# One reduction moved past a step of the recurrence on VectorE, and a two-element step size moved from VectorE to GpSimd

**Trace summary.** The page is one execution under the profiler, slowest core; times in us unless marked ns, Lnnn a source line. Parts: engine busy times, 40 slices in busy tenths (PEclk is TensorE's granted clock), DMA queues, the critical chain, the costliest instruction groups (busy, mean ns, idle before and its releaser), DMA issues.

```text
span 382.2 us, 16724 instructions
## 1 busy us (share of the span) xinstructions
PE 366.8 (96%) x5880; PEld 328.1 (86%) x5970; DVE 336.8 (88%) x1299; ACT 269.9 (71%) x721; POOL 221.9 (58%) x693
## 2 busy tenths in 40 slices
PE   7999999999999999999999999999999999999985
PEld 3888888999998989899999998999999989998643
DVE  5788999999998999899989999999999989977985
ACT  3868677777777777677777776777777767766664
POOL 3246556666766666666666666666666666754420
PEclk9999999999999999999999999999999999999999
DMA  7911132134222344342243433331333332310241
GB/s 250 398 57 44 43 71 56 20 84 87 65 65 57 72 85 85 88 84 68 69 51 71 84 87 86 85 81 34 75 69 86 84 86 59 57 41 19 45 83 42
DMA packets 51924, 30.31 MB, mean 79 GB/s; under 512 B 34305, under 2 KB 50817, under 8 KB 51457
## 3 DMA queue, kind: packets, MB, share of 16 engines
q1 hardware_dynamic: 50976, 27.93, 30.2%
q10 hardware_dynamic: 864, 1.31, 1.0%
HBM read 17.17 MB, written 4.19 MB: 56 GB/s over the span
## 4 chain that ended last, share of the span: by engine, by line
PE 84%; DVE 6%; issue 4%; ACT 2%; POOL 2%; DMA 1%; another core or an unknown queue 0%; DVEq 0%; SPq 0%; POOLq 0%; ACTq 0%
PE z_bank L1251 27%; PE z_bank L1303 15%; PE front L1283 8%; PE front L1296 7%; PE z_bank L1337 7%; PE down_bank L1428 7%; PE u_bank L1382 5%; PE g_bank L1382 3%; PE front L1348 2%; PE g_bank L1367 1%; PE g_bank L1360 1%; DMA ctx_in<-ctx_t 1%; ACT state L453 1%; DVE ret L856 1%; POOL kept_lo L247 1%
## 5 line engine op out<-in xcount | busy, mean ns | idle before, releaser
L239 POOL TENSOR_TENSOR kept<-state,scaled_gate 128x32 f32<-128x32 f32 x215 | 56.5, 263 | 99.9 <-ACT state L453 97.6
L453 ACT ACTIVATE state<-z_bank 128x32 f32<-128x32 f32 x256 | 50.5, 197 | 81.7 <-PE z_bank L1251 76.0
L1251 PEld LDWEIGHTS z_bank<-kept_hi,a_part 128*128 128x128 f16 x2040 | 84.1, 96 | 20.0 <-ACT z_bank L512 5.7
L1251 PE MATMUL z_bank<-kept_lo,a_part 128*128 128x16 f16 x2040 | 90.3, 170 | 1.2 <-POOL kept_lo L247 0.6
L1251 PE MATMUL z_bank<-kept_hi,a_part 128*128 128x16 f16 x2040 | 89.2, 170 | 1.9 <-ACT z_bank L512 0.2
L1251 PEld LDWEIGHTS z_bank<-kept_lo,a_part 128*128 128x128 f16 x2040 | 68.8, 96 | 5.9 <-POOL kept_lo L247 1.9
L804 DVE TENSOR_TENSOR kept_hi<-state,scaled_gate 128x32 f16<-128x32 f32 x255 | 49.3, 193 | 22.9 <-ACT state L453 18.2
L247 POOL TENSOR_TENSOR kept_lo<-kept,kept_hi 128x32 f16<-128x32 f32 x215 | 53.1, 247 | 22.9 <-DVE kept_hi L804 8.3
L1428 PE MATMUL down_bank<-w_q,hq_t 128*128 128x256 bf16 x256 | 55.6, 270 | 0.6 <-ACT hq_t L566 0.5
L529 ACT ACTIVATE silu<-g_bank,gu_step 128x512 f32<-128x512 f32 x64 | 44.0, 687 | 13.7 <-remote 12.1
L942 DVE TENSOR_TENSOR h<-silu,u_bank 128x256 f32<-128x256 f32 x120 | 49.6, 415 | 0.5 <-issue 0.3
(11 more groups left out here) (112 smaller groups left out, 747.4 us busy)
## 6 DMA issues: line engine op xcount, KB each, us to landing
x_in<-x SPq DMA_DIRECT2D x32, 128.0 KB, 2.5
ctx_in<-ctx_t SPq DMA_DIRECT2D x32, 128.0 KB, 3.0
x_res<-x SPq DMA_DIRECT2D x32, 128.0 KB, 2.6
out<-x_out SPq DMA_DIRECT2D x32, 128.0 KB, 1.7
w_f<-w_gate SPq DMA_DIRECT2D x1, 1024.0 KB, 8.5
w_f<-w_up SPq DMA_DIRECT2D x1, 1024.0 KB, 9.8
w_f<-w_down SPq DMA_DIRECT2D x1, 1024.0 KB, 11.0
hq_t<-hq SPq DMA_TRANSPOSE x30, 3.5
```

The costliest lines, as they stand in the source:

```text
L239: ops.tensor_tensor(kept[:, :, :], state_before(eng, tile, s), scaled_gate[tile % 2][:, :, s, :], ALU.mult).then_inc(kept_done[s], 1)
L453: nc.scalar.activation(state[tile % 2][:, :, s, :], z[tile % 2][:, :, s, :], ACT.Tanh, scale=z_scale).then_inc(state_done[s], 1)
L1251: last = nc.tensor.matmul(z[tile % 2][:, n, s, :], a_part[part][:, k, n * P:(n + 1) * P], kept_part[:, k, :], start=False, stop=True, skip ...
```

**Old kernel.**

| | before |
|---|---|
| time, median of 3 runs | 385.09 us |
| the profiled execution: its time / its span | 384.02 us / 382.2 us |
| TensorE matmul busy | 366.8 us (96%) |
| VectorE busy | 336.8 us (88%) |
| ScalarE busy | 269.9 us (71%) |
| GpSimd busy | 221.9 us (58%) |
| granted TensorE clock, all 40 slices | 9 (full speed) |
| share of the chain that ended last | PE 84%, DVE 6%, issue 4%, ACT 2%, POOL 2% |

**Computes.**

```python
# attention-like recurrence, 256 steps, batch 16, 256 features
r = decay * r + kt * vt
inp = (qt * r) @ Wi.T + bi
gate = sigmoid(inp @ Wg.T + bg)
blended = gate * state + (1.0 - gate) * inp
state = tanh(blended @ A.T + inp @ Bm.T)
out = state @ Wo.T + bo
...
# feed-forward part, on y = layernorm(x + out); act_quant takes max|.| of each row
g = silu(act_quant(y) @ weight_quant(w_gate).T)
h = g * (act_quant(y) @ weight_quant(w_up).T)
x = x + act_quant(h) @ weight_quant(w_down).T
```

**Modification.** VectorE's loop makes the fourth partial maximum (quarter 3) after quarter 2, behind `kept_high(p, 0)`; it stood ahead of it. `gate_up_step(p - 2)` leaves VectorE's loop and is written on GpSimd, behind `kept_low(p - 1, 7)` and ahead of `variance(p + 2, 1)`. The four calls of `gate_up_step` in the written-out end stay on VectorE, at their places.

```diff
+        def gate_up_step(eng, ops, tile):
+            if not active(tile):
+                return
+            if tile == 0:
+                eng.wait_ge(w_meaned, 2)
+            after(eng, y_step_done, tile)
+            after(eng, silu_done[1], tile - 2)
+            after(eng, h_scale_done, tile - 2)
+            ops.tensor_scalar(gu_step[tile % 2][:, :], w_mean[:, 0:2], y_step[:, :], None,
+                                    ALU.mult).then_inc(gu_step_done, 1)
...
                 kept_full(pool, nc.gpsimd, p - 1, 7)
                 kept_low(pool, nc.gpsimd, p - 1, 7)
+                gate_up_step(pool, nc.gpsimd, p - 2)
                 if p != 0:
                     variance(p + 2, 1)
                     turned_mean(p + 2)
...
                     norm_mean(p + 2, 1)
                     carry_over(p + 2)
                     clamp_z(p)
-                    max_quarter(p - 3, 3)
                     kept_high(p, 0)
                     kept_here(p, 0)
                     prepare(p, 0)
                     max_quarter(p - 3, 2)
-                    gate_up_step(p - 2)
+                    max_quarter(p - 3, 3)
                     h_largest(p - 3)
                     scan(p + 2)
                     kept_high(p, 1)
...
-            gate_up_step(28)
+            gate_up_step(dve, nc.vector, 28)
```

More of the change, by code:

```diff
@@ L921, in y_rounded @@
                                         ALU.add).then_inc(y_round_done, 1)
[L923 to L932, removed]
             def up_quarter(tile, q):
@@ L1172, in _ @@
             kept_high(31, 1)
-            gate_up_step(29)
+            gate_up_step(dve, nc.vector, 29)
             max_quarter(28, 3)
@@ L1200, in _ @@
             max_quarter(29, 0)
-            gate_up_step(30)
+            gate_up_step(dve, nc.vector, 30)
             up_quarter(29, 3)
@@ L1220, in _ @@
             y_rounded(dve, 31)
-            gate_up_step(31)
+            gate_up_step(dve, nc.vector, 31)
             up_half(30, 0)
```

**After the run.** Slower: a run takes 0.72% more time than it did.

The changed kernel takes 388.63 us, the median of 5 runs (388.15 to 389.07), against 385.17 us for the kernel before (5 runs, 385.01 to 386.02). The ratio is 1.0072, 95% interval 1.0037 to 1.0107: slower by 1.4 to 4.1 us, most likely 2.8 us. The profiled execution of the changed kernel took 388.15 us with a span of 385.7 us at full clock.

What follows compares the result with a forecast made beforehand. Bound by TensorE's stream and, nearly level, the ring of one step. A small gain at kept of step 0 in some phases against 0.3 us lost gave no change, 385.0 us; range 383.5 to 386.6 us.

Steps and rivals of the forecast that it cites:

- only the start of a step's products counts: TensorE, 96% busy, makes 84% of the chain; only moving the start of a step's products matters, in 27 phases.
- kept_hi of step 0 could start 0.08 us sooner: Ahead of step 0: kept_hi could start 0.08 us sooner, reaching TensorE only if GpSimd's kept, 0.14 us after the state, moves.
- VectorE would have about 0.18 us more between the two kept_hi: Between steps 0 and 1: about 0.18 us more; less the 0.08 gained, kept_hi of step 1 starts 0.10 us later.
- its 0.33 us maximum: Between steps 0 and 1: the moved maximum of 0.41 us, some 0.33 not overlapped, while gu_step's 0.22 us leaves VectorE.
- 0.09 us of slack ahead of TensorE: Step 1: kept_lo ends 0.14 us before TensorE takes it, 0.09 after the semaphore; the delay left is about 0.01 us a phase.
- The way to slower that the prediction named: Nothing gained ahead of step 0; 0.18 less 0.09 us lost in each of 27 phases, 2.4 us; chance of slower 0.26.
- about 6 us are taken from VectorE and come off no path: VectorE over the whole kernel: 6 us of its work removed, shortening no path.
- GpSimd's new operation fits its idle time: On GpSimd: the new operation, about 0.2 us, fits the 0.39 us of idle time before kept of step 0.

Runs made afterwards that it cites:

- the scan last: The changed kernel with VectorE's order quarter 2, quarter 3, kept_hi of step 1, joined maximum, scan; 397.54 us, run once.

**Why the prediction was wrong.**

The main cause of the measured 388.63 us is this: the maximum that was moved between kept_hi of steps 0 and 1 makes VectorE's 0.76 us scan end 0.25 us later against the recurrence, and step 1 of the recurrence hangs on that scan's end. The interval from the state of step 0 to that of step 1 grew from 1.50 to 1.64 us in the median of 27 phases. With the reduction's move alone it grew to 1.77 us and the kernel took 392.63 us; with gu_step on GpSimd alone it stayed at 1.50 us and the kernel took 384.16 us, ratio 0.9998. Two more orders leave kept_hi of step 1 free to start 0.22 to 0.23 us behind its state: with the scan ahead of it, ended before the step's GpSimd work, the interval was 1.50 us again; with the scan right behind it, beside that work, it was 1.64 us. Both kernels were slower than the changed one all the same, 390.46 and 392.62 us, as their next interval grew from 1.31 to 1.51 and 1.42 us.

Point by point:

- *That only the start of a step's products counts, and that the change acts between the state of step 7 and the products of step 1:* right. The other intervals are unchanged in the median.
- *That kept_hi of step 0 could start 0.08 us sooner and that this would bring nothing, as GpSimd's kept comes 0.14 us behind the state:* GpSimd's part was right to the hundredth (203.99 against the state's end at 203.85). But kept_hi started 0.09 us behind the state's end, not 0.03, so only about 0.02 us of the 0.08 were gained.
- *That VectorE would have about 0.18 us more between the two kept_hi, and kept_hi of step 1 would start 0.10 us later:* this term failed. The time between the two kept_hi grew by 0.27 us (1.53 to 1.80), and kept_hi of step 1 started 0.25 us later against the state of step 7. From the start of the quarter behind kept_hi of step 0 to the joined maximum it took 0.62 us before and 0.88 us after (204.05 to 204.93), 0.26 us more. The prediction took, net, 0.15 us off its 0.33 us maximum for the missing gu_step; 0.07 us came off. Gu_step had run in a gap: the joined maximum starts 0.20 us behind the end of the last quarter with it (202.42 to 202.62) and 0.14 us without it (204.79 to 204.93), and without it and without the reorder it still started 0.62 us behind the last quarter's start, with 0.21 us idle.
- *That 0.09 us of slack ahead of TensorE would swallow the 0.10 us:* the slack was of about that size. Kept_lo started 0.22 us later against the state of step 7 and its products 0.14 us later, which puts the slack at 0.08 us. It was set against a delay less than half of the real one. The way to slower that the prediction named, 387.5 us, was of this kind, with 0.09 us a phase where 0.14 were measured.
- *That about 6 us are taken from VectorE and come off no path:* in the old order they came off no path (ratio 0.9998 with gu_step on GpSimd alone), but VectorE's busy time fell by 3.4 us only (336.8 to 333.4); part of gu_step had run beside the end of the last quarter (202.33 against 202.42).
- *That GpSimd's new operation fits its idle time:* right. It took 0.29 us there, more than the 0.2 expected and the 0.22 on VectorE, and kept of step 0 started 0.34 us behind the start of the state, as before.
- *Left out altogether:* that GpSimd's own operation is held by the scan. In the changed kernel kept of step 1 takes 0.47 us and ends at 205.86, 0.04 us behind the scan, where it took 0.25 us before. By the rows, kept_lo waited there for kept_hi, which ended at 205.92, so VectorE's queue was the later of the two by a few hundredths. But the queue is not the whole price: with kept_hi freed by writing the scan behind it, kept_lo lasted 0.57 us and the interval stayed at 1.64 us. Either way the step waits for the scan to end.

Why a few phases of each kernel fall outside the usual pattern, at other places in each, was not tested. They make 1.0 of the 4.8 us lost between steps 0 and 1, and nearly all of the 1.2 us gained between steps 7 and 0. Nor is it known why kept_hi of step 0 of the changed kernel starts 0.09 us behind the state's end where that of step 2 starts 0.03 us behind it.

**What to carry to other kernels.**

Where an engine's queue ends in a fixed piece of work just ahead of a step of a serial ring, look for the last long operation in that queue and ask what moves its end; the step may depend on it twice, by the queue and by the other engine. Before counting an operation's duration as freed, see whether its neighbours wait for one another across it: then it ran for nothing, and taking it away brings nothing, as here in its old place; between two quarters, in the new order, the same operation was worth 0.13 us. And a slack read from one row is to be set against the sum of all that is inserted, since here a slack that was nearly right did not help against a delay that was read at less than half its size.

**What the runs showed of the hardware that was not expected.**

A GpSimd operation on tensors in SBUF that begins while VectorE runs the scan does not end before it. Kept_lo of 128 x 32 elements took 0.24 us beside a maximum (the scan ahead of quarter 3), 0.57 us begun 0.28 us into the scan (the scan written behind kept_hi of step 1), and 0.72 us begun 0.07 us into it (the scan last); kept took 0.47 us begun 0.33 us into it (the changed kernel) and 0.61 us begun 0.20 us into it (the reduction's move alone). The ends lie 0.03 to 0.05 us behind the scan's in all of them. With the scan written behind kept_hi of step 1, kept had begun ahead of the scan and kept its 0.26 us; its last 0.20 us lay beside the scan, and the scan took 0.81 us instead of 0.76. The reductions, which read one tensor, and the product of silu with u_bank, which reads the second from PSUM, left GpSimd's durations as they were: kept_lo took 0.24 us from 202.95 us on, beside the product of 202.67 us (0.42 us) in the changed kernel.

The Trainium skill, "SBUF — State Buffer", section "SBUF: two separate sides", says that GpSimd shares a pair of SBUF ports with VectorE as an exclusive lock: whichever of a GpSimd operation that reads SBUF and a VectorE operation with two SBUF inputs starts first has the pair for its whole duration, and the other blocks. By that rule, the traces agree where the scan is first: kept and kept_lo end just behind it. Where kept is first they agree in sign only: the scan is 0.05 us longer, less than the 0.20 us for which the two lie side by side in the trace. And kept_hi, which has two inputs in SBUF too, shows no hold: begun 0.05 us ahead of kept (203.94 and 203.99 us), it left kept at 0.27 us. Its section "Who interferes with whom" says that a VectorE instruction with at most one SBUF input, outside the two-port modes, doesn't contend; the maximum of 196.96 us beside a kept_lo of 0.24 us, in the kernel with the scan ahead of quarter 3, agrees.

A joined maximum of 4 elements started 0.21 us behind the end of the last partial maximum with nothing between them (203.18 against 202.97), in the kernel with gu_step on GpSimd alone, and 0.14 us in the changed kernel (204.93 against 204.79); a dependent operation behind the maximum of y started 0.03 to 0.04 us behind its end (207.83 to 207.86 us in the kernel before). The joined maximum waits for four semaphores in the program; whether they make the difference was not tried.
